# Expert results scattered to token order in the expert stages instead of gathered in the stage behind them

## The chip, the cores and the metric

The kernel runs on one core of a Trainium2 chip. The metric is the device time of one execution in microseconds, the median of the runs.

## The reference

The input x has 8 x 256 tokens of 256 numbers. Four blocks follow one another, each on a normalised input and added to x: cross attention, a transformer block (attention and a mixture of 8 experts, of which each token takes one), a second cross attention, and a mixture of 15 experts of which each token takes three:

```python
x = x + _L0_xattn_ref(_layernorm(x), ctx_768, ...)
x = x + _L0_ffn_ref(_layernorm(x), ...)      # attention, then one of 8 experts, hidden 1024
x = x + _L1_xattn_ref(_layernorm(x), ctx_768, ...)
x = x + _L1_ffn_ref(_layernorm(x), ...)

# inside _L1_ffn_ref: n = 2048 tokens, E = 15, K = 3, H = D = 256
shared = jax.nn.relu(xt @ sW1 + sb1) @ sW2 + sb2
probs = jax.nn.softmax(xt @ router_W + router_b, axis=-1)
top_p, top_i = jax.lax.top_k(probs, K)
cw = cw.at[jnp.arange(n)[:, None], top_i].set(top_p)
h = jax.nn.relu(jnp.einsum('nd,edh->neh', xt, eW1) + eb1)
ye = jnp.einsum('neh,ehd->ned', h, eW2) + eb2
routed = jnp.einsum('ned,ne->nd', ye, cw)
return (shared + routed).reshape(b, l, d)
```

## The kernel before

The kernel is a row of blocks, each of which ends on all engines before the next starts. Tokens lie 128 to a tile, 16 tiles. For each mixture a routing block gives every (token, choice) a slot in a list ordered by expert and padded to whole tiles of 128, and GpSimd scatters the token rows to their slots in DRAM with indirect DMAs of 128 rows (`zs`). The expert block takes the slots tile by tile (23 tiles in the first mixture, 62 in the second), with the weights of the tile's expert, and SyncE stores each result tile to DRAM as it lies (`ys`). The block behind it gathers the rows back into token order with indirect DMAs on GpSimd: 16 at the start of the second cross attention, and 48 in the last block, the join, where VectorE multiplies each by its gate, adds it to x, and SyncE stores x.

Of the kernel before, what the change touches and what calls it, by code (L numbers as in the profile page):

```python
# [29 lines left out]
I32 = mybir.dt.int32  # L30
# [21 lines left out]
NC = 16  # L52

# [43 lines left out]
def tile2(t, b):  # L97

    return t[:, bass.ds(b * (QT * D), QT * D)]

# [40 lines left out]
def build(nc, a, out):  # L141
    ctx = ExitStack()
    with ctx:
# [11 lines left out]
        m["z"] = sb("z_all", [P, NT * D])  # L155
        W1WORDS = E0 * KD * HID0
        m["w1"] = sb("w1_all", [P, W1WORDS])
# [13 lines left out]
        m["cw"] = sb("cw", [P, NT, E1 + 1])  # L171
        m["route"] = []
# [6 lines left out]
        m["zs0"] = scratch("zs0", [TILES0 * P, D])  # L179
        m["ys0"] = scratch("ys0", [TILES0 * P, D])  # L180
        m["zs1"] = scratch("zs1", [TILES1 * P, D])
        m["ys1"] = scratch("ys1", [TILES1 * P, D])
# [16 lines left out]
def cross0(nc, a, m):  # L199
# [256 lines left out]
    def zero_slots(pool):  # L456

        for name, tiles in (("zs0", TILES0), ("zs1", TILES1)):
            for t in range(0, tiles, NT):
                k = min(NT, tiles - t)  # L460
                pool.dma_start(m[name][t * P:(t + k) * P, :].rearrange("(t p) d -> p t d", p=P),
                               m["z"][:, 0:k * D].rearrange("p (t d) -> p t d", d=D))\
                    .then_inc(m["zero_fill"], 16)
# [24 lines left out]
    with nc.Block() as block:  # L488
# [29 lines left out]
        @block.gpsimd  # L518
        def _(pool):
            pool.memset(v1.rearrange("p a g w -> p (a g) w")[:, :, DH0:W], 1.0).then_inc(start, 1)  # L520
            pool.memset(v2.rearrange("p a g w -> p (a g) w")[:, :, DH0:W], 0.0).then_inc(start, 1)
            pool.memset(m["power"][:, :], -0.5).then_inc(start, 1)
            pool.memset(m["cw"][:, :, :], 1.0).then_inc(start, 1)
            pool.memset(m["z"][:, :], 0.0).then_inc(start, 1)
            pool.wait_ge(start, 5)
            turns(pool, pool_turn)

        @block.tensor
        def _(pe):
            pe.wait_ge(kv_in, 32)  # L530
            pe.wait_ge(start, 5)
            turns(pe, pe_turn)
# [22 lines left out]
def self0(nc, a, m):  # L555
# [244 lines left out]
    def dve_first_norm(dve, f):  # L800
        ln_apply(dve, ln[0], lambda q: tile1(x, f, q), lambda q: tile1(z, f, q), f).then_inc(y0_ready, 1)

    def dve_side(dve, s, b, par, pre, front, tail):
# [5 lines left out]
        if front and s == 0:  # L809
            ge(dve, y0_ready, f + 1)  # L810
            dve.memset(ln[1]["spare"], 0.0)
            ln_stats(dve, ln[1], lambda q: tile1(z, f, q), f)
        if front and s == 1:
            ln_variance(dve, ln[1], f)
        if front and s == 2:
            ge(dve, f_job, 4 * f - 3)
            ln_apply(dve, ln[1], lambda q: tile1(z, f, q), lambda q: xn[:, q, :], f).then_inc(xn_ready, 1)
# [18 lines left out]
        if tail and s == 8:  # L836
            ge(dve, t_job, 4 * t + 2)
            ge(dve, x_added, t)
            dve.tensor_tensor(y1, t_ps[:, :], tile2(z, t), ALU.add).then_inc(t_dve, 1)
# [28 lines left out]
    def pool_turn(pool, b, par, pre, front, heads, tail):  # L868
        f, t = b + 1, b - 1
        for s in range(n):  # L870
# [17 lines left out]
            if tail and s == 13:  # L888
                ge(pool, n2_ready, t + 1)
                pool.tensor_tensor(tmp, n2, w["ln2w"].unsqueeze(1).to_broadcast([P, QT, D]), ALU.mult).then_inc(t_pool, 1)  # L890
                ge(pool, t_pool, 2 * t + 1)
                pool.tensor_tensor(tile2(z, t).rearrange("p (q d) -> p q d", q=QT), tmp,
                                   w["ln2b"].unsqueeze(1).to_broadcast([P, QT, D]), ALU.add).then_inc(t_pool, 1)
# [42 lines left out]
    with nc.Block() as block:  # L936
# [12 lines left out]
        def _(pool):  # L949
# [4 lines left out]
            pool.nop().then_inc(ones_set, 1)  # L954
# [25 lines left out]
def route(nc, a, m, which):  # L980
# [25 lines left out]
    src = m["z"]  # L1006
# [14 lines left out]
    with nc.Block() as block:  # L1021
# [51 lines left out]
        def _(dve):  # L1073
# [6 lines left out]
            dve.wait_ge(m["route_in"], 16 * 8)  # L1080
            if which == 1:
# [25 lines left out]
            if which == 1:  # L1107
                step(dve.tensor_tensor(m["cw"][:, :, 0:E], oh[0],
                                       over_e(m["top_p"][:, 0, :]), ALU.mult))
                for k in (1, 2):  # L1110
                    step(dve.tensor_tensor(eq, oh[k], over_e(m["top_p"][:, k, :]), ALU.mult))
                    step(dve.tensor_tensor(m["cw"][:, :, 0:E], m["cw"][:, :, 0:E], eq, ALU.add))
            dve.wait_ge(rank_ready, 1)
# [41 lines left out]
        def _(pool):  # L1155
            pool.wait_ge(m["zero_fill"], 16 * 6)
            for k in range(top):
                pool.wait_ge(slots_ready, k + 1)
                for t in range(NT):
                    pool.indirect_dma_start(zs, bass.IndirectOffsetOnAxis(m["slots"][:, k, t:t + 1], 0),  # L1160
                                            src[:, t * D:(t + 1) * D], None).then_inc(sent, 16)
# [5 lines left out]
def moe(nc, a, m, which):  # L1167
# [7 lines left out]
    zt = cv.take(P, U, D)  # L1175
# [8 lines left out]
    else:  # L1184
# [4 lines left out]
    y_out = [sem(tag + f"y_out{i}") for i in range(U)]  # L1189
    t_full, zT_ready, h_full, hT_ready, y_full, y_ready = (  # L1190
        sem(tag + s) for s in ("t_full", "zT_ready", "h_full", "hT_ready", "y_full", "y_ready"))
    if which == 1:
# [104 lines left out]
    def dve_Y(dve, j, u, behind):  # L1297
# [3 lines left out]
        dve.tensor_copy(y[:, u, :], y_ps[u % 2][:, 0:D]).then_inc(y_ready, 1)  # L1301
# [17 lines left out]
    def store(sp, j, u):  # L1319
        sp.wait_ge(y_ready, j + 1)  # L1320
        sp.dma_start(ys[bass.ds(j * P, P), :], y[:, u, :]).then_inc(y_out[u], 16)
# [5 lines left out]
    def sp_step(sp, j, u, more):  # L1327
        if more:
            sp.wait_ge(t_full, j + AHEAD - U + 1)
            load(sp, j + AHEAD, (u + AHEAD) % U)  # L1330
            load_w1(sp, j + AHEAD, (u + AHEAD) % U)
        store(sp, j, u)
# [17 lines left out]
    def dve_step(dve, j, u, behind, e, left=4):  # L1350
# [4 lines left out]
    with nc.Block() as block:  # L1355
        @block.sync
        def _(sp):
# [8 lines left out]
            sp.wait_ge(t_full, 1)  # L1366
            load(sp, U, 0)
# [6 lines left out]
            for j in range(V * (TURNS - 1), tiles):  # L1374
                sp_step(sp, j, j % U, j + AHEAD < tiles)
            for u in range(U):
                sp.wait_ge(y_out[u], 16 * ((tiles + U - 1 - u) // U))
# [56 lines left out]
        def _(dve):  # L1434
            if which == 1:
                dve.wait_ge(m["we_in"], 16 * (2 * (B - 2) + 1))
            if which == 1:
                e = list(owners(mybir.EngineType.DVE, 0, 4)) + (tiles - 3) * [None]
                dve_G(dve, 0, 0, e[0])
                for j in range(tiles):  # L1440
                    if (j + 1) % 4 == 0 and j + 1 < tiles:
                        n = min(4, tiles - j - 1)
                        e[j + 1:j + 1 + n] = owners(mybir.EngineType.DVE, j + 1, n)
                    dve_step(dve, j, j % U, j >= U, e[j + 1], tiles - j)
                return
            e = owners(mybir.EngineType.DVE, 0, V + 1)
            dve_G(dve, 0, 0, e[0])
            for j in range(V):
                dve_step(dve, j, j % U, j >= U, e[j + 1])
            with dve.Fori(1, TURNS) as i:  # L1450
                e = owners(mybir.EngineType.DVE, i * V, V + 1)
                for u in range(V):
                    dve_step(dve, i * V + u, u % U, True, e[u + 1])
            e = list(owners(mybir.EngineType.DVE, V * TURNS, tiles - V * TURNS)) + [None]
            for j in range(V * TURNS, tiles):
                dve_step(dve, j, j % U, True, e[j + 1 - V * TURNS], tiles - j)
# [25 lines left out]
def cross1(nc, a, m):  # L1482
# [116 lines left out]
    def dve_turn(dve, b, par, first, second, third):  # L1599
# [5 lines left out]
        if first:  # L1605
            for i, group in enumerate(ROW_GROUPS):
                if f == group[0] if isinstance(f, int) else i == len(ROW_GROUPS) - 1:
                    ge(dve, row_in[i], 16 * QT * len(group))
# [36 lines left out]
    def rows(pool, i):  # L1645

        for t in range(ROW_GROUPS[i][0] * QT, (ROW_GROUPS[i][-1] + 1) * QT):
            pool.indirect_dma_start(got[:, t, :], None, m["ys0"],
                                    bass.IndirectOffsetOnAxis(m["slots"][:, 0, t:t + 1], 0)).then_inc(row_in[i], 16)

    def pool_turn(pool, b, par, first, second, third):
        if first:
            ln_power(pool, ln[0], b + 1)
        if isinstance(b, int) and b in (-1, 0):
            rows(pool, b + 3)
        if second:
# [3 lines left out]
            pool.tensor_copy(tile2(z, b), n3.rearrange("p q d -> p (q d)")).then_inc(z_kept, 1)  # L1660
# [12 lines left out]
    with nc.Block() as block:  # L1673
        @block.sync
        def _(sp):
            for dst, name in ((sw1, "sw1"), (sw2, "sw2"), (sb1, "sb1")):
# [14 lines left out]
        def _(pool):  # L1691
            pool.memset(v[:, :, D:D + 1], 1.0).then_inc(ones_set, 1)
            rows(pool, 0)
            rows(pool, 1)
# [20 lines left out]
def join1(nc, a, m, out):  # L1715

    got = Carve(m["w2"], m["W1WORDS"]).take(P, TOP1, NT, D)
    sem = m["sem"]

    groups = [range(0, 6), range(6, 10), range(10, 14), range(14, NT)]  # L1720
    row_in, joined, stored = [sem(f"j1_row_in{i}") for i in range(len(groups))], sem("j1_joined"), sem("j1_stored")
    x = m["x"]
    with nc.Block() as block:  # L1723
        @block.sync
        def _(sp):
            for b in range(B):
                sp.wait_ge(joined, (QT * TOP1) * (b + 1))
# [3 lines left out]
        @block.gpsimd  # L1731
        def _(pool):
            for i, group in enumerate(groups):
                for t in group:
                    for k in range(TOP1):
                        pool.indirect_dma_start(got[:, k, t, :], None, m["ys1"],  # L1736
                                                bass.IndirectOffsetOnAxis(m["slots"][:, k, t:t + 1], 0))\
                            .then_inc(row_in[i], 16)

        @block.vector  # L1740
        def _(dve):
            for i, group in enumerate(groups):
                dve.wait_ge(row_in[i], 16 * TOP1 * len(group))
                for t0 in range(group[0], group[-1] + 1, QT):
                    for k in range(TOP1):
                        tiles = [t for t in (t0, t0 + 1) if t in group]
                        for t in tiles:
                            if k:
                                dve.wait_ge(joined, TOP1 * t0 + len(tiles) * (k - 1) + (t - t0) + 1)
                            dve.scalar_tensor_tensor(x[:, t * D:(t + 1) * D], got[:, k, t, :], m["top_p"][:, k, t:t + 1],  # L1750
                                                     x[:, t * D:(t + 1) * D], ALU.mult, ALU.add).then_inc(joined, 1)
# [64 lines left out]
```

## Time and profile before

| | |
|---|---|
| time, median of 3 runs (range) | 1215.89 us (1214.99 to 1216.96) |
| the profiled execution, its own time | 1216.15 us |
| its span in the trace | 1214.3 us |
| busy share of the span | PE 78%, PEld 66%, DVE 45%, ACT 36%, POOL 26% |
| first expert block to the next block's start | 598 to 781.5 us, 23 tiles |
| second expert block, first transpose to last result copy | 996.0 to 1138.8 us, 62 tiles |
| in 1000 to 1139 us: DVE L1292 x124, L1301 x62 | 37.9 and 26.2 us busy |
| the join | 1141.7 to 1214.3 us |

PE is TensorE, PEld its weight loads, DVE VectorE, ACT ScalarE, POOL GpSimd, SP SyncE. Times in the trace are microseconds from the start of the span; L and a number is a line of the kernel.

### The profile page before, as it was taken

What the parts mean: (1) busy time and instruction counts of PE and PEld (TensorE: products, weight loads), DVE (VectorE), ACT (ScalarE), POOL (GpSimd) and SP (SyncE); (2) the same over time, 40 slices, a digit from 0 to 9 for tenths busy, and PEclk for the clock granted to TensorE, in tenths of its full rate; (3) what the DMA queues carried; (4) which work ended last, traced back from release to release, by engine and by line L of the source; (5) the groups of instructions that cost most, each with busy time, mean ns of one, the idle gap of its engine ahead of it and who ended that gap; (6) DMA issues with size and microseconds to landing.
All of it is one profiled execution on the core that took longest, in us unless ns stands there. A gap on an engine that the chain in (4) does not pass through costs nothing. (4 is left out here: it accounts for less than half of the span.)

```text
span 1214.3 us, 22945 instructions
## 1 busy us (share of the span) xinstructions
PE 943.1 (78%) x7896; PEld 798.0 (66%) x7897; DVE 543.6 (45%) x1380; ACT 442.2 (36%) x994; POOL 316.0 (26%) x322
## 2 busy tenths in 40 slices
PE   7999999855889798885099999789978419999400
PEld 4677777744778687884089999668866218888300
DVE  2565566634888777884000000134645104444223
ACT  3554444404776676782011112123332003333100
POOL 2200000012355444453500000151113730000376
PEclk9999999977898998896589999878989859999755
DMA  6290000033333322221485554143201223334233
GB/s 209 67 323 8 8 1 0 1 143 92 93 88 93 93 67 79 74 59 74 171 289 180 191 184 134 57 151 101 99 1 48 104 83 105 121 115 122 89 119 121
DMA packets 83768, 126.18 MB, mean 104 GB/s; under 512 B 10672, under 2 KB 67008, under 8 KB 79584
## 3 DMA queue, kind: packets, MB, share of 16 engines
q1 hardware_dynamic: 73552, 95.84, 24.7%
q0 software_dynamic: 8960, 27.93, 7.1%
q10 hardware_dynamic: 1168, 1.21, 0.3%
q8 instruction: 59, 0.97, 0.3%
q14 instruction: 29, 0.24, 0.1%
HBM read 82.74 MB, written 42.21 MB: 103 GB/s over the span
## 5 line engine op out<-in xcount | busy, mean ns | idle before, releaser
L1261 PE MATMUL bank<-w_all,r_all 128*128 x616 | 146.9, 380 | 0.0
L722 ACT ACTIVATE r_all<-bank,r_all 128x256 f32<-128x256 f32 x256 | 108.7, 482 | 56.5 <-DVE r_all L773 55.8
L1301 DVE COPY r_all<-bank 128x256 f32<-128x256 f32 x85 | 36.0, 423 | 198.5 <-PE bank L1261 192.7
L1261 PEld LDWEIGHTS bank<-w_all,r_all 128*128 128x128 f32 x616 | 110.6, 190 | 12.0 <-issue 0.4
L1736 POOL DMA_INDIRECT w_all<-ys,slots x48 | 51.5, 1073 | 169.3 <-PEq L1723 155.0
L773 DVE TENSOR_REDUCE r_all<-bank 128x2 f32<-128x512 f32 x128 | 86.3, 681 | 13.8 <-PE bank L610 13.4
L1268 ACT COPY r_all<-bank 128x256 f32<-128x256 f32 x85 | 31.8, 374 | 165.1 <-PE bank L1207 161.7
L620 PE MATMUL bank<-ident,r_all 128*128 128x128 f32 x512 | 89.7, 304 | 2.6 <-issue 2.0
L1227 PE MATMUL bank<-r_all,w_all 128*128 128x128 f32 x736 | 88.3, 279 | 4.4 <-DMA w_all<-in_w 4.4
L1207 PE MATMUL bank<-ident,r_all 128*128 128x128 f32 x170 | 34.3, 285 | 72.4 <-issue 70.5
L1227 PEld LDWEIGHTS bank<-r_all,w_all 128*128 128x128 f32 x736 | 86.4, 196 | 4.9 <-issue 4.8
L1292 DVE TENSOR_SCALAR r_all<-bank,r_all 128x128 f32<-128x128 f32 x124 | 37.9, 346 | 112.8 <-PE bank L1252 112.7
L779 POOL TENSOR_TENSOR r_all<-r_all 128x512 f16<-128x512 f32 x64 | 76.3, 1193 | 45.2 <-ACT r_all L729 45.2
L610 PE MATMUL bank<-w_all 96*128 96x256 bf16 x256 | 55.7, 305 | 39.7 <-ACT r_all L722 30.1
L729 ACT COPY r_all<-bank 128x512 f32<-128x512 f32 x128 | 76.1, 595 | 18.4 <-PE bank L620 17.8
L1207 PEld LDWEIGHTS bank<-ident,r_all 128*128 128x128 f32 x170 | 22.9, 145 | 84.8 <-DMA r_all<-zs 42.7
L138 POOL TENSOR_TENSOR r_all<-r_all,power 128x2 f32<-128x2 f32 x32 | 22.3, 698 | 213.4 <-DVE r_all L120 212.7
L640 PEld LDWEIGHTS bank<-r_all 128*128 128x128 bf16 (+1 forms) x2048 | 72.8, 99 | 5.5 <-issue 2.3
L1160 POOL DMA_INDIRECT zs<-z_all,slots x64 | 61.7, 964 | 53.8 <-DVEq L1127 34.9
L620 PEld LDWEIGHTS bank<-ident,r_all 128*128 128x128 f32 x512 | 70.9, 159 | 4.1 <-ACT r_all L722 0.8
L1277 ACT ACTIVATE r_all<-bank 128x512 f32<-128x512 f32 x46 | 25.0, 594 | 131.8 <-PE bank L1261 120.5
L640 PE MATMUL bank<-r_all 128*128 128x17 bf16 (+1 forms) x2048 | 72.1, 172 | 0.6 <-POOL r_all L779 0.6
(186 smaller groups left out, 1818.3 us busy)
## 6 DMA issues: line engine op xcount, KB each, us to landing
w_all<-in_w SPq DMA_DIRECT2D x31, 1024.0 KB, 5.0
r_all<-zs SPq DMA_DIRECT2D x85, 128.0 KB, 2.1
ys<-r_all SPq DMA_DIRECT2D x85, 128.0 KB, 1.7
zs<-z_all POOLq DMA_DIRECT2D x4, 2048.0 KB, 20.1
w_all<-in_ew SPq DMA_DIRECT2D x12, 640.0 KB, 5.0
w_all<-k_parts SPq DMA_DIRECT2D x16, 384.0 KB, 4.2
q_parts<-w_all SPq DMA_DIRECT2D x24, 128.0 KB, 2.3
k_parts<-w_all SPq DMA_DIRECT2D x8, 384.0 KB, 2.6
```

What stands on the lines that cost most here:

```text
L610: ins = pe.matmul(s_ps[h % 2][:, q * S:(q + 1) * S], qS[:, h, q * P:(q + 1) * P], kS[:, h, :], start=True, stop=True)
L620: ins = pe.transpose(pt_ps[h % 2][:, at:at + P], p[:, h % 2, q, kt * P:(kt + 1) * P], ident[:, :])
L640: ins = pe.matmul(o, lhsT, v[:, par, kt * H1 + h, :], start=(k == 0), stop=(k == 4 * QT - 1))
L722: ins = act.activation(p[:, h % 2, q, :], s_ps[h % 2][:, q * S:(q + 1) * S], ACT.Exp, bias=nmax[:, h % 2, q:q + 1])
L729: act.copy(pT[:, h % 4, :], pt_ps[h % 2][:, :]).then_inc(pt_ev, 1)
L773: dve.tensor_reduce(nmax[:, h % 2, :], s_ps[h % 2][:, :].rearrange("p (q k) -> p q k", q=QT), AX, ALU.max, negate=True).then_inc(max_done, 1)
L779: eng.tensor_tensor(p2[:, h % 4, :], pT[:, h % 4, :], p1[:, h % 4, :, :, 1].rearrange("p k n -> p (k n)"), ALU.subtract).then_inc(done, 1)
L1160: pool.indirect_dma_start(zs, bass.IndirectOffsetOnAxis(m["slots"][:, k, t:t + 1], 0), src[:, t * D:(t + 1) * D], None).then_inc(sent, 16)
L1207: ins = pe.transpose(t_ps[:, k * P:(k + 1) * P], zt[:, u, k * P:(k + 1) * P], m["ident"][:, :])
L1227: ins = pe.matmul(ps[1 + 2 * p + i // 4][:, i % 4 * P:(i % 4 + 1) * P], w1u[:, u, k, i * P:(i + 1) * P], zT[:, p, k, :], start=(k == 0), s ...
L1261: ins = pe.matmul(y_ps[p][:, 0:D], hT[:, p, i, :], w2[:, bass.ds(e * (MK * D) + i * D, D)], start=(i == 0), stop=(i == MK - 1))
L1736: pool.indirect_dma_start(got[:, k, t, :], None, m["ys1"], bass.IndirectOffsetOnAxis(m["slots"][:, k, t:t + 1], 0))\
```

## The change

Every row that a routing block scatters becomes longer: 256 numbers of the token, then 16 integers that hold its destination and, in the second mixture, 16 gates, one of each per expert. `z` gets these columns (288 words a token), `cw` becomes a part of it. In the expert blocks VectorE copies the destination (and the gate, at the column of the tile's expert) out of each loaded tile, multiplies the result by the gate in the second mixture, and GpSimd scatters the result tile to the row of its token with an indirect DMA, in plane k of `ys` for choice k; padding rows go to a plane that nobody reads. The next block loads `ys` with plain DMAs: 4 in the second cross attention, 24 in the join, shared by SyncE and ScalarE, where VectorE adds two tiles at a time.

```diff
+def number_rows(pool, m, base):
+    return pool.iota(m["dest"], [[1, NT], [0, 16]], base=base, channel_multiplier=NT)
...
-        m["z"] = sb("z_all", [P, NT * D])
+        m["z"] = sb("z_all", [P, NT, ZW])
...
-        m["zs1"] = scratch("zs1", [TILES1 * P, D])
-        m["ys1"] = scratch("ys1", [TILES1 * P, D])
+        m["zs1"] = scratch("zs1", [TILES1 * P, ZW])
+        m["ys1"] = scratch("ys1", [4 * B * S, D])
...
# route
+                step(dve.scalar_tensor_tensor(eq, oh[2], 2.0, oh[1], ALU.mult, ALU.add))
+                step(dve.scalar_tensor_tensor(eq, eq, float(B * S), over_e(m["tokens"][:, :]), ALU.mult, ALU.add))
+                step(dve.tensor_copy(m["dest"][:, :, 0:E], eq))
...
                     pool.indirect_dma_start(zs, bass.IndirectOffsetOnAxis(m["slots"][:, k, t:t + 1], 0),
-                                            src[:, t * D:(t + 1) * D], None).then_inc(sent, 16)
+                                            src[:, t, 0:width], None).then_inc(sent, 16)
...
# expert blocks
-        dve.tensor_copy(y[:, u, :], y_ps[u % 2][:, 0:D]).then_inc(y_ready, 1)
+        if which == 0:
+            dve.tensor_copy(y[:, u, :], y_ps[u % 2][:, 0:D]).then_inc(y_ready, 1)
+        else:
+            dve.tensor_scalar(y[:, u, :], y_ps[u % 2][:, 0:D], m["gate"][:, j:j + 1], None, ALU.mult).then_inc(y_ready, 1)
+
+    def dve_meta(dve, j, u, e):
+        dve.wait_ge(z_in[u], 16 * ((j - u) // U) + 16 if isinstance(j, int) else j * (16 // U) + (16 - 16 // U * u))
+        if which == 1:
+            dve.tensor_copy(m["gate"][:, j:j + 1], zt[:, u, bass.ds(e + GATE, 1)])
+        dve.tensor_copy(m["to"][:, bass.ds(j, 1)], zt[:, u, bass.ds(e + DEST, 1)].bitcast(I32)).then_inc(meta_ready, 1)
...
-    def store(sp, j, u):
-        sp.wait_ge(y_ready, j + 1)
-        sp.dma_start(ys[bass.ds(j * P, P), :], y[:, u, :]).then_inc(y_out[u], 16)
+    def store(pool, j, u):
+        pool.wait_ge(y_ready, j + 1)
+        pool.indirect_dma_start(ys, bass.IndirectOffsetOnAxis(m["to"][:, j:j + 1], 0), y[:, u, :], None).then_inc(y_out[u], 16)
...
             sp.wait_ge(t_full, j + AHEAD - U + 1)
+            sp.wait_ge(meta_ready, j + AHEAD - U + 1)
             load(sp, j + AHEAD, (u + AHEAD) % U)
             load_w1(sp, j + AHEAD, (u + AHEAD) % U)
-        store(sp, j, u)
...
-    def dve_step(dve, j, u, behind, e, left=4):
+    def dve_step(dve, j, u, behind, e, e_meta, left=4):
+        if left > 3:
+            dve_meta(dve, j + 3, (u + 3) % U, e_meta)
...
# second cross attention
-        for t in range(ROW_GROUPS[i][0] * QT, (ROW_GROUPS[i][-1] + 1) * QT):
-            pool.indirect_dma_start(got[:, t, :], None, m["ys0"],
-                                    bass.IndirectOffsetOnAxis(m["slots"][:, 0, t:t + 1], 0)).then_inc(row_in[i], 16)
+        ts = slice(ROW_GROUPS[i][0] * QT, (ROW_GROUPS[i][-1] + 1) * QT)
+        sp.dma_start(got[:, ts, :], m["ys0"][0:B * S, :].rearrange("(p t) d -> p t d", t=NT)[:, ts, :]).then_inc(row_in[i], 16)
...
# join
+    planes = m["ys1"].rearrange("(k p t) d -> k p t d", p=P, t=NT)
+    def rows(eng, b, k):
+        ts = slice(b * QT, (b + 1) * QT)
+        eng.dma_start(got[:, k, ts, :], planes[k, :, ts, :]).then_inc(row_in[b][0], 16)
...
-        @block.gpsimd
-        def _(pool):
-            for i, group in enumerate(groups):
-                for t in group:
-                    for k in range(TOP1):
-                        pool.indirect_dma_start(got[:, k, t, :], None, m["ys1"],
-                                                bass.IndirectOffsetOnAxis(m["slots"][:, k, t:t + 1], 0))\
-                            .then_inc(row_in[i], 16)
+        @block.scalar
+        def _(act):
+            for b in range(B):
+                rows(act, b, 1)
+                if b % 2 == 1:
+                    rows(act, b, 2)
...
+                    dve.tensor_tensor(tile2(x, b), tile2(x, b), got[:, k, b * QT:(b + 1) * QT, :]
+                                      .rearrange("p t d -> p (t d)"), ALU.add).then_inc(joined, 1)
```

## Rows read from the trace of the kernel before

**Rows 1.** Groups, 1141 to 1214.3 us: busy us, mean ns | idle before, releasers.

```profile
L1736 POOL DMA_INDIRECT w_all<-ys,slots x48 | 51.5, 1073 | 169.3 <-PEq L1723 155.0 <-issue 14.3
L1750 DVE SCALAR_TENSOR_TENSOR x_all<-w_all,top_p,x_all 128x256 f32<-128x256 f32 x48 | 19.4, 477 | 53.7 <-DMA w_all<-ys,slots 53.7
```

**Rows 2.** DMA queues, same stretch: packets, MB, share of 16 engines.

```profile
q0 software_dynamic: 2304, 6.29, 30.0%
q1 hardware_dynamic: 1152, 2.10, 7.7%
```

**Rows 3.** Timeline at block borders: start, us, instruction [idle before <-releaser].

```profile
787.58 0.69 DVE L1609 TENSOR_TENSOR x_all<-x_all,r_all 128x512 f32<-128x512 f32 x1 [8.33 <-DMA r_all<-ys,slots]
...
985.80 0.96 POOL L1160 DMA_INDIRECT zs<-z_all,slots  x1 [0.30 <-issue]
992.60 0.35 SPq L1359 DMA_DIRECT2D r_all<-in_eb1T  x1
...
1138.40 0.42 DVE L1301 COPY r_all<-bank 128x256 f32<-128x256 f32 x1 [0.68 <-PE bank L1261]
1141.73 0.97 POOL L1736 DMA_INDIRECT w_all<-ys,slots  x1 [154.96 <-PEq L1723]
```

More of the change, by code:

```diff
@@ L52 @@
 NC = 16
+DEST, GATE, ZW, ZW0 = D, D + 16, D + 32, D + 8
 class Chain:
@@ L99, in tile2, with ztile2, ztile1 @@
     return t[:, bass.ds(b * (QT * D), QT * D)]
+def ztile2(z, b):
+    return z[:, bass.ds(b * QT, QT), 0:D]
+def ztile1(z, b, q):
+    return z[:, bass.ds(b * QT + q, 1), 0:D].rearrange("p o d -> p (o d)")
+def number_rows(pool, m, base):
+    return pool.iota(m["dest"], [[1, NT], [0, 16]], base=base, channel_multiplier=NT)
 def tile1(t, b, q):
@@ L154, in build @@
         m["x"] = sb("x_all", [P, NT * D])
-        m["z"] = sb("z_all", [P, NT * D])
+        m["z"] = sb("z_all", [P, NT, ZW])
+        m["tokens"] = sb("tokens", [P, NT])
         W1WORDS = E0 * KD * HID0
-        m["w1"] = sb("w1_all", [P, W1WORDS])
+        m["w1"] = sb("w1_all", [P, E1 * (KD * HID1 + M1 * D)])
         m["w2"] = sb("w2_all", [P, W1WORDS])
@@ L170, in build @@
         m["top_p"] = sb("top_p", [P, TOP1, NT])
-        m["cw"] = sb("cw", [P, NT, E1 + 1])
-        m["route"] = []
+        m["cw"] = m["z"][:, :, GATE:GATE + 16]
+        m["dest"] = m["z"][:, :, DEST:DEST + 16].bitcast(I32)
+        m["to"], m["gate"] = sb("to", [P, TILES1], I32), sb("gate", [P, TILES1])
+        m["route"], m["row_in"] = [], []
         for i, (e, tiles) in enumerate(((E0, TILES0), (E1, TILES1))):
@@ L178, in build @@
         m["k_parts"] = nc.dram_tensor("k_parts", [2, 6, DH1, H1 // 2, 2 * S], BF16, kind="Internal").ap()
-        m["zs0"] = scratch("zs0", [TILES0 * P, D])
-        m["ys0"] = scratch("ys0", [TILES0 * P, D])
-        m["zs1"] = scratch("zs1", [TILES1 * P, D])
-        m["ys1"] = scratch("ys1", [TILES1 * P, D])
+        m["zs0"] = scratch("zs0", [TILES0 * P, ZW0])
+        m["ys0"] = scratch("ys0", [4 * B * S, D])
+        m["zs1"] = scratch("zs1", [TILES1 * P, ZW])
+        m["ys1"] = scratch("ys1", [4 * B * S, D])
         for s in ("const_in", "w2_in", "w_self_in", "zero_fill", "we_in", "route_in"):
@@ L456, in zero_slots @@
     def zero_slots(pool):
-        for name, tiles in (("zs0", TILES0), ("zs1", TILES1)):
+        for name, tiles, width in (("zs0", TILES0, ZW0), ("zs1", TILES1, ZW)):
             for t in range(0, tiles, NT):
@@ L461, in zero_slots @@
                 pool.dma_start(m[name][t * P:(t + k) * P, :].rearrange("(t p) d -> p t d", p=P),
-                               m["z"][:, 0:k * D].rearrange("p (t d) -> p t d", d=D))\
-                    .then_inc(m["zero_fill"], 16)
+                               m["z"][:, 0:k, 0:width]).then_inc(m["zero_fill"], 16)
     def pool_turn(pool, b, par, front, heads, tail):
@@ L522, in _ @@
             pool.memset(m["power"][:, :], -0.5).then_inc(start, 1)
-            pool.memset(m["cw"][:, :, :], 1.0).then_inc(start, 1)
-            pool.memset(m["z"][:, :], 0.0).then_inc(start, 1)
-            pool.wait_ge(start, 5)
+            pool.memset(m["z"][:, :, 0:D], 0.0).then_inc(start, 1)
+            pool.memset(m["cw"], 1.0).then_inc(start, 1)
+            number_rows(pool, m, TOP1 * B * S).then_inc(start, 1)
+            pool.wait_ge(start, 6)
             turns(pool, pool_turn)
@@ L530, in _ @@
             pe.wait_ge(kv_in, 32)
-            pe.wait_ge(start, 5)
+            pe.wait_ge(start, 6)
             turns(pe, pe_turn)
@@ L800, in dve_first_norm @@
     def dve_first_norm(dve, f):
-        ln_apply(dve, ln[0], lambda q: tile1(x, f, q), lambda q: tile1(z, f, q), f).then_inc(y0_ready, 1)
+        ln_apply(dve, ln[0], lambda q: tile1(x, f, q), lambda q: ztile1(z, f, q), f).then_inc(y0_ready, 1)
     def dve_side(dve, s, b, par, pre, front, tail):
@@ L811, in dve_side @@
             dve.memset(ln[1]["spare"], 0.0)
-            ln_stats(dve, ln[1], lambda q: tile1(z, f, q), f)
+            ln_stats(dve, ln[1], lambda q: ztile1(z, f, q), f)
         if front and s == 1:
@@ L816, in dve_side @@
             ge(dve, f_job, 4 * f - 3)
-            ln_apply(dve, ln[1], lambda q: tile1(z, f, q), lambda q: xn[:, q, :], f).then_inc(xn_ready, 1)
+            ln_apply(dve, ln[1], lambda q: ztile1(z, f, q), lambda q: xn[:, q, :], f).then_inc(xn_ready, 1)
         if front and s == 6:
@@ L838, in dve_side @@
             ge(dve, x_added, t)
-            dve.tensor_tensor(y1, t_ps[:, :], tile2(z, t), ALU.add).then_inc(t_dve, 1)
+            dve.tensor_tensor(y1.rearrange("p (q d) -> p q d", q=QT), t_ps[:, :].rearrange("p (q d) -> p q d", q=QT),
+                              ztile2(z, t), ALU.add).then_inc(t_dve, 1)
         if tail and s == 9:
@@ L891, in pool_turn @@
                 ge(pool, t_pool, 2 * t + 1)
-                pool.tensor_tensor(tile2(z, t).rearrange("p (q d) -> p q d", q=QT), tmp,
+                pool.tensor_tensor(ztile2(z, t), tmp,
                                    w["ln2b"].unsqueeze(1).to_broadcast([P, QT, D]), ALU.add).then_inc(t_pool, 1)
@@ L953, in _ @@
             pool.wait_ge(m["zero_fill"], 16 * 6)
-            pool.nop().then_inc(ones_set, 1)
+            number_rows(pool, m, 0).then_inc(ones_set, 1)
             ln_power(pool, ln[0], 0)
@@ L1005, in route @@
     zs = m[f"zs{which}"]
-    src = m["z"]
+    src, width = m["z"], (ZW0, ZW)[which]
     if which == 1:
@@ L1080, in _ @@
             dve.wait_ge(m["route_in"], 16 * 8)
+            if which == 0:
+                dve.tensor_copy(m["tokens"][:, :], m["dest"][:, :, 0])
             if which == 1:
@@ L1174, in moe @@
     cv = Carve(m["r"], m["RW"])
-    zt = cv.take(P, U, D)
+    ZR = (ZW0, ZW)[which]
+    zt = cv.take(P, U, ZR)
     zT = cv.take(P, 2, KD, P)
@@ L1189, in moe @@
     y_out = [sem(tag + f"y_out{i}") for i in range(U)]
+    m["row_in"] += [(z_in[u], 16 * ((tiles + U - 1 - u) // U)) for u in range(U)]
     t_full, zT_ready, h_full, hT_ready, y_full, y_ready = (
         sem(tag + s) for s in ("t_full", "zT_ready", "h_full", "hT_ready", "y_full", "y_ready"))
+    meta_ready = sem(tag + "meta_ready")
     if which == 1:
@@ L1300, in dve_Y @@
             dve.wait_ge(y_out[u], (j - u) * (16 // U))
-        dve.tensor_copy(y[:, u, :], y_ps[u % 2][:, 0:D]).then_inc(y_ready, 1)
+        if which == 0:
+            dve.tensor_copy(y[:, u, :], y_ps[u % 2][:, 0:D]).then_inc(y_ready, 1)
[6 more added lines that the diff above has]
+        dve.tensor_copy(m["to"][:, bass.ds(j, 1)], zt[:, u, bass.ds(e + DEST, 1)].bitcast(I32)).then_inc(meta_ready, 1)
     def load(sp, j, u):
@@ L1366, in _ @@
             sp.wait_ge(t_full, 1)
+            sp.wait_ge(meta_ready, 1)
             load(sp, U, 0)
@@ L1375, in _ @@
                 sp_step(sp, j, j % U, j + AHEAD < tiles)
+        @block.gpsimd
+        def _(pool):
+            for j in range(tiles):
+                store(pool, j, j % U)
             for u in range(U):
-                sp.wait_ge(y_out[u], 16 * ((tiles + U - 1 - u) // U))
+                pool.wait_ge(y_out[u], 16 * ((tiles + U - 1 - u) // U))
         @block.tensor
@@ L1437, in _ @@
             if which == 1:
-                e = list(owners(mybir.EngineType.DVE, 0, 4)) + (tiles - 3) * [None]
+                e = list(owners(mybir.EngineType.DVE, 0, 4)) + tiles * [None]
+                for j in range(3):
+                    dve_meta(dve, j, j, e[j])
                 dve_G(dve, 0, 0, e[0])
                 for j in range(tiles):
[L1441 to L1444, printed above, removed]
+                    if (j + 3) % 4 == 0 and j + 3 < tiles:
+                        n = min(4, tiles - j - 3)
+                        e[j + 3:j + 3 + n] = owners(mybir.EngineType.DVE, j + 3, n)
+                    dve_step(dve, j, j % U, j >= U, e[j + 1], e[j + 3], tiles - j)
                 return
-            e = owners(mybir.EngineType.DVE, 0, V + 1)
-            dve_G(dve, 0, 0, e[0])
+            for j in range(3):
+                dve_meta(dve, j, j, 0)
             for j in range(V):
-                dve_step(dve, j, j % U, j >= U, e[j + 1])
+                dve_step(dve, j, j % U, j >= U, None, 0)
             with dve.Fori(1, TURNS) as i:
-                e = owners(mybir.EngineType.DVE, i * V, V + 1)
                 for u in range(V):
-                    dve_step(dve, i * V + u, u % U, True, e[u + 1])
-            e = list(owners(mybir.EngineType.DVE, V * TURNS, tiles - V * TURNS)) + [None]
+                    dve_step(dve, i * V + u, u % U, True, None, 0)
             for j in range(V * TURNS, tiles):
-                dve_step(dve, j, j % U, True, e[j + 1 - V * TURNS], tiles - j)
+                dve_step(dve, j, j % U, True, None, 0, tiles - j)
 def cross1_weights(m):
@@ L1607, in dve_turn @@
                 if f == group[0] if isinstance(f, int) else i == len(ROW_GROUPS) - 1:
-                    ge(dve, row_in[i], 16 * QT * len(group))
+                    ge(dve, row_in[i], 16)
             dve.tensor_tensor(tile2(x, f), tile2(x, f), got[:, bass.ds(f * QT, QT), :].rearrange("p q d -> p (q d)"),
@@ L1643, in dve_turn, with rows @@
             ln_apply(dve, ln[1], lambda q: tile1(x, b, q), lambda q: n3[:, q, :], b).then_inc(n3_ready, 1)
-    def rows(pool, i):
-        for t in range(ROW_GROUPS[i][0] * QT, (ROW_GROUPS[i][-1] + 1) * QT):
-            pool.indirect_dma_start(got[:, t, :], None, m["ys0"],
-                                    bass.IndirectOffsetOnAxis(m["slots"][:, 0, t:t + 1], 0)).then_inc(row_in[i], 16)
+    def rows(sp, i):
+        ts = slice(ROW_GROUPS[i][0] * QT, (ROW_GROUPS[i][-1] + 1) * QT)
+        sp.dma_start(got[:, ts, :], m["ys0"][0:B * S, :].rearrange("(p t) d -> p t d", t=NT)[:, ts, :]).then_inc(row_in[i], 16)
     def pool_turn(pool, b, par, first, second, third):
@@ L1653, in pool_turn @@
             ln_power(pool, ln[0], b + 1)
-        if isinstance(b, int) and b in (-1, 0):
-            rows(pool, b + 3)
         if second:
@@ L1659, in pool_turn @@
             pool.tensor_tensor(pool_spare, m["power"][:, 0:1], m["power"][:, 0:1], ALU.mult)
-            pool.tensor_copy(tile2(z, b), n3.rearrange("p q d -> p (q d)")).then_inc(z_kept, 1)
+            pool.tensor_copy(ztile2(z, b), n3).then_inc(z_kept, 1)
     def turns(eng, turn):
@@ L1675, in _ @@
         def _(sp):
+            for i in range(len(ROW_GROUPS)):
+                rows(sp, i)
             for dst, name in ((sw1, "sw1"), (sw2, "sw2"), (sb1, "sb1")):
@@ L1692, in _ @@
             pool.memset(v[:, :, D:D + 1], 1.0).then_inc(ones_set, 1)
-            rows(pool, 0)
-            rows(pool, 1)
             turns(pool, pool_turn)
@@ L1718, in join1 @@
     sem = m["sem"]
-    groups = [range(0, 6), range(6, 10), range(10, 14), range(14, NT)]
-    row_in, joined, stored = [sem(f"j1_row_in{i}") for i in range(len(groups))], sem("j1_joined"), sem("j1_stored")
+    planes = m["ys1"].rearrange("(k p t) d -> k p t d", p=P, t=NT)
+    row_in = m["row_in"]
+    joined, stored = sem("j1_joined"), sem("j1_stored")
     x = m["x"]
+    def rows(eng, b, k):
+        ts = slice(b * QT, (b + 1) * QT)
+        eng.dma_start(got[:, k, ts, :], planes[k, :, ts, :]).then_inc(row_in[b][0], 16)
     with nc.Block() as block:
@@ L1726, in _ @@
             for b in range(B):
-                sp.wait_ge(joined, (QT * TOP1) * (b + 1))
+                rows(sp, b, 0)
+                if b % 2 == 0:
+                    rows(sp, b, 2)
+            for b in range(B):
+                sp.wait_ge(joined, TOP1 * (b + 1))
                 sp.dma_start(out[:, b * QT * D:(b + 1) * QT * D], tile2(x, b)).then_inc(stored, 16)
             sp.wait_ge(stored, 16 * B)
-        @block.gpsimd
-        def _(pool):
-            for i, group in enumerate(groups):
-                for t in group:
-                    for k in range(TOP1):
-                        pool.indirect_dma_start(got[:, k, t, :], None, m["ys1"],
-                                                bass.IndirectOffsetOnAxis(m["slots"][:, k, t:t + 1], 0))\
-                            .then_inc(row_in[i], 16)
+        @block.scalar
+        def _(act):
+            for b in range(B):
+                rows(act, b, 1)
+                if b % 2 == 1:
+                    rows(act, b, 2)
         @block.vector
         def _(dve):
[L1742 to L1751, printed above, removed]
+            for b in range(B):
+                dve.wait_ge(row_in[b][0], row_in[b][1] + 16 * TOP1)
+                for k in range(TOP1):
+                    if k:
+                        dve.wait_ge(joined, TOP1 * b + k)
+                    dve.tensor_tensor(tile2(x, b), tile2(x, b), got[:, k, b * QT:(b + 1) * QT, :]
+                                      .rearrange("p t d -> p (t d)"), ALU.add).then_inc(joined, 1)
 def kernel(**inputs):
```

## The prediction

> Two places matter. In the last stage GpSimd bounds the kernel: the join starts at 1141.7 us, once the last expert tile is out, and 48 gathers of 1.07 us with 0.3 us of issue between them [rows 1] take about 66 of the 73 us to the end; VectorE has 53.7 us of idle time waiting for their rows. The data itself is small: 6.29 MB took 30.0% of the 16 queues' time over 73.3 us, or 22 us of full DMA, and the 2.10 MB of output another 5.6 us [rows 2].
>
> The change removes the gathers. The 24 plain loads need no GpSimd, so the join becomes bound by DMA: about 2 us to the first landing, 22 + 6 us of transfers, about 2 us for the last adds and the tail of the last store, some 31 us where 73 stood. That is 42 us less.
>
> Moved into the expert stages: one scatter per tile on GpSimd, 0.95 + 0.30 us. A tile of the second stage takes 2.3 us and TensorE sets that, so GpSimd, idle there now, keeps up; the two small copies per tile on VectorE fit in its 1.1 us of idle time per tile. What shows is the last scatter of each stage: a scatter of 985.80 let the next block start only at 992.60, where the plain store after 1138.40 let it start at 1141.73 [rows 3]; I charge 3 us for each of the two stages. At the start of the second cross attention the first add came at 787.58 after 8.33 us of waiting for gathers [rows 3]; a plain load should bring it 3 us sooner, and the queue of gathers behind it goes from GpSimd, 2 us more. The three extra VectorE operations of the routing end before the ranks arrive. Rows of 1,152 bytes for 1,024 should leave the scatters bound by GpSimd.
>
> Sum: 1215.9 - 42 + 6 - 5 = 1175 us.
>
> The strongest way to slower: the scatters of the expert stages, or the wider ones of the routing, take not 1.25 but about 3 us each when rows, loads and weights share the queues; 62 tiles at 3.0 us for 2.3 cost 43 us and 64 wider scatters at another 0.3 us cost 19 us, in all about 1237 us.
>
> I predict 1175 us, between 1165 and 1189. Faster by over 0.2%: 0.94; within 0.2%: 0.02; slower by over 0.2%: 0.04.

## The result and the profile after

The changed kernel takes 1170.55 us (median; 1167.28 to 1173.16) where the kernel before took 1215.49 us beside it: a ratio of 0.9625, 95% interval 0.9606 to 0.9645, so 43 to 48 us less. The profiled execution took 1167.28 us, with a span of 1165.5 us for 1214.3.

The join, from the groups of the changed kernel in 1139 to 1165.5 us (busy us, mean ns | idle before, releasers), answers to [rows 1]:

```profile
L1798 DVE TENSOR_TENSOR x_all<-x_all,w_all 128x512 f32<-128x512 f32 x24 | 16.1, 690 | 15.6 <-DMA w_all<-ys 15.1
```

Its DMA queues and issues in the same stretch (packets, MB, share of 16 engines; then count, KB each, median us to landing) answer to [rows 2]:

```profile
DMA packets 4608, 8.39 MB, mean 317 GB/s; under 512 B 512, under 2 KB 512, under 8 KB 4608
...
q1 hardware_dynamic: 2880, 5.24, 54.5%
q10 hardware_dynamic: 1728, 3.15, 33.2%
...
w_all<-ys SPq DMA_DIRECT2D x12, 256.0 KB, 7.8
w_all<-ys ACTq DMA_DIRECT2D x12, 256.0 KB, 7.7
out<-x_all SPq DMA_DIRECT2D x8, 256.0 KB, 6.2
```

The timeline of the end, from the last two scatters of the second expert block on (start, us, instruction, idle before):

```profile
1130.42 0.96 POOL L1358 DMA_INDIRECT ys<-r_all,to  x1 [0.48 <-DVE r_all L1331]
...
1131.68 0.96 POOL L1358 DMA_INDIRECT ys<-r_all,to  x1 [0.31 <-DMA ys<-r_all,to]
1139.71 6.71 SPq L1770 DMA_DIRECT2D w_all<-ys  x12
1139.72 7.04 ACTq L1770 DMA_DIRECT2D w_all<-ys  x12
1144.52 2.14 DVE L1798 TENSOR_TENSOR x_all<-x_all,w_all 128x512 f32<-128x512 f32 x3 [13.30 <-DMA w_all<-ys]
...
1148.10 2.14 DVE L1798 TENSOR_TENSOR x_all<-x_all,w_all 128x512 f32<-128x512 f32 x3 [1.44 <-DMA w_all<-ys]
1150.60 12.41 DVE L1798 TENSOR_TENSOR x_all<-x_all,w_all 128x512 f32<-128x512 f32 x18 [0.36 <-DMA w_all<-ys]
```

The join is 25.8 us long (1139.71 to 1165.5) for 72.6 (1141.73 to 1214.3). GpSimd is gone from it; the DMA queues work for 88% of it, and the last 18 adds follow one another without a gap. But 7.1 us pass between the end of the last scatter instruction (1132.64) and the first load. No engine has a row in them, and the DMA queues move data only until about 1134.2, the rows of that last scatter; from there to 1139.70 they move nothing.

The borders ahead of it, in the same view, answer to [rows 3]:

```profile
779.05 0.96 POOL L1358 DMA_INDIRECT ys<-r_all,to  x1 [2.49 <-DVE r_all L1329]
783.94 1.77 SPq L1693 DMA_DIRECT2D r_all<-ys  x4
...
787.03 0.69 DVE L1654 TENSOR_TENSOR x_all<-x_all,r_all 128x512 f32<-128x512 f32 x1 [8.25 <-DMA r_all<-ys]
...
978.16 0.96 POOL L1184 DMA_INDIRECT zs<-z_all,slots  x1 [0.30 <-issue]
985.01 0.36 SPq L1398 DMA_DIRECT2D r_all<-in_eb1T  x1
```

The second expert block itself is as long as it was: from the load of `eb1T` (985.01; 992.60 before) to the end of the last result copy (1131.21; 1138.82) 146.2 us in both. In its rows GpSimd keeps up: of its 94.1 us of idle time 18.6 lie before the first scatter and 75.5 between the scatters. VectorE has idle time left after two more copies per tile, of the gate and of the destination (groups of 992 to 1139.5 us, which leave out the copies of the first three tiles):

```profile
L1358 POOL DMA_INDIRECT ys<-r_all,to x62 | 59.4, 958 | 94.1 <-DVE r_all L1331 93.8 <-DMA ys<-r_all,to 0.3
L1319 DVE TENSOR_SCALAR r_all<-bank,r_all 128x128 f32<-128x128 f32 x124 | 37.9, 346 | 39.3 <-PE bank L1279 36.9 <-issue 2.0
L1338 DVE COPY to<-r_all 128x1 int32 x59 | 8.6, 146 | 0.0
```

The two spans add up like this:

| stretch | before | after | difference |
|---|---|---|---|
| last result copy of the first expert block to the next block's start | 2.3 | 5.2 | +2.9 |
| from there to the first add of the cross attention | 6.1 | 3.1 | -3.0 |
| first add to the last logits of that block | 116.0 | 108.4 | -7.5 |
| last result copy of the second expert block to the join | 2.9 | 8.5 | +5.6 |
| the join | 72.6 | 25.8 | -46.8 |
| the rest, as a sum | | | 0.0 |
| span | 1214.3 | 1165.5 | -48.8 |

In the rest the first expert block begins 0.3 us later and is 0.8 us shorter, and the second routing is 0.5 us longer; executions of kernels that are the same there differ by as much.

### The profile page after: what moved, and what is told of

It reads as the page before. It is cut to its first block and busy times, and to the rows that moved or that the text cites. A ratio compares the mean times of both kernels' runs of the same rounds, so it can differ in the third digit from the quotient of the medians.

```text
span 1165.5 us, 23057 instructions
## 1 busy us (share of the span) xinstructions
PE 939.4 (81%) x7896; PEld 795.2 (68%) x7897; DVE 557.6 (48%) x1506; ACT 442.0 (38%) x994; POOL 330.6 (28%) x345
## 5 line engine op out<-in xcount | busy, mean ns | idle before, releaser
L1358 POOL DMA_INDIRECT ys<-r_all,to x85 | 81.4, 957 | 254.5 <-DVE r_all L1329 160.4
L1329 DVE COPY r_all<-bank 128x256 f32<-128x256 f32 x23 | 9.8, 424 | 160.9 <-PE bank L1288 160.9
L261 PE MATMUL bank<-w_all 96*128 96x256 f32 (+1 forms) x256 | 62.2, 394 | 7.2 <-DMA w_all<-in_wv 6.1
```

The costliest lines, as they stand in the source:

```text
L261: ins = pe.matmul(bank[:, i * S:(i + 1) * S], w[:, k, (mt + i) * P:(mt + i + 1) * P], xT[:, k, :], start=(k == 0), stop=(k == kn - 1))
L1358: pool.indirect_dma_start(ys, bass.IndirectOffsetOnAxis(m["to"][:, j:j + 1], 0), y[:, u, :], None).then_inc(y_out[u], 16)
```

## Experiments: what held the join

**Half the bytes per gather.** The kernel before; each gather brings rows of 512 bytes, and VectorE adds half rows.

```diff
-                        pool.indirect_dma_start(got[:, k, t, :], None, m["ys1"],
+                        pool.indirect_dma_start(got[:, k, t, 0:D // 2], None, m["ys1"].rearrange("r (h d) -> (r h) d", h=2),
```

> The kernel before, but each of the join's 48 gathers brings rows of 512 bytes (it takes them from other places of the results) and VectorE adds only those halves, so that half of the routed sum is left out. Theory (GpSimd's issue bounds the join): a gather still costs 0.95 to 1.1 us plus 0.3 us of issue, and the join still takes 70 to 73 us, about 1214 us in all. Rival (the scattered rows themselves, 6.29 MB in pieces of 1 KB, bound it): half the bytes take the join to about 40 to 50 us and the kernel to about 1190 us.

Measured, in one execution: 1211.74 us, the join 69.1 us (1140.82 to 1209.9). The groups in 1139 to 1212 us:

```profile
L1736 POOL DMA_INDIRECT w_all<-ys,slots x48 | 49.0, 1021 | 169.6 <-PEq L1723 155.2 <-issue 14.3
L1750 DVE SCALAR_TENSOR_TENSOR x_all<-w_all,top_p,x_all 128x128 f32<-128x128 f32 x48 | 13.0, 344 | 56.6 <-DMA w_all<-ys,slots 56.6
```

Half the bytes took 3.5 us off a join of 72.6: a little under the 70 to 73 us of the theory, far above the 40 to 50 of the rival. The median gather takes 0.95 us and 0.3 us of issue with 512 bytes a row as with 1,024. The means, 1.02 and 1.07 us, are higher through a few long gathers, all of them beside a run of VectorE's adds. Two rows of the kernel before (timeline, 1164 to 1176 us):

```profile
1165.77 7.21 DVE L1750 SCALAR_TENSOR_TENSOR x_all<-w_all,top_p,x_all 128x256 f32<-128x256 f32 x18 [26.94 <-DMA w_all<-ys,slots]
...
1169.75 4.05 POOL L1736 DMA_INDIRECT w_all<-ys,slots  x1 [0.30 <-issue]
```

and two of the one with half rows:

```profile
1164.68 4.82 DVE L1750 SCALAR_TENSOR_TENSOR x_all<-w_all,top_p,x_all 128x128 f32<-128x128 f32 x18 [26.76 <-DMA w_all<-ys,slots]
...
1167.21 3.11 POOL L1736 DMA_INDIRECT w_all<-ys,slots  x1 [0.30 <-issue]
```

In both the long gather ends 0.8 us after VectorE's run does, and so it is at the two later runs of 12 adds in each trace. Why it waits no run here was made to show. Such gathers cost 6.0 us of the old join and 3.6 us of this one. So the shorter adds, and not the fewer bytes, account for most of the 3.5 us: 2.5 us less of long gathers, and 0.8 us less for the last six adds. What held the join was one GpSimd instruction after the other.

**The plain loads in smaller pieces.** The changed kernel with 48 loads of 1 KB rows for 24 of 2 KB.

```diff
-        ts = slice(b * QT, (b + 1) * QT)
-        eng.dma_start(got[:, k, ts, :], planes[k, :, ts, :]).then_inc(row_in[b][0], 16)
+        for t in range(b * QT, (b + 1) * QT):
+            eng.dma_start(got[:, k, t, :], planes[k, :, t, :]).then_inc(row_in[b][0], 16)
```

> The changed kernel with the join's loads split into 48 of 128 rows of 1 KB, 24 on each of the two queues, where it had 24 of 2 KB. Theory (what counted was that no GpSimd instruction stands behind each load): 48 issues of 0.43 us on two queues take about 11 us, and the join stays at 26 to 29 us. Rival (the gain came from pieces of 2 KB for 1 KB): the load takes the 22 us of DMA time that the gathers took for the same bytes, the join 31 to 36 us.

Measured, in one execution: 1172.55 us, the join 28.1 us (1142.57 to 1170.7). Its DMA in 1142 to 1171 us:

```profile
DMA packets 8064, 8.39 MB, mean 289 GB/s; under 512 B 896, under 2 KB 7040, under 8 KB 8064
...
w_all<-ys SPq DMA_DIRECT2D x24, 128.0 KB, 5.2
w_all<-ys ACTq DMA_DIRECT2D x24, 128.0 KB, 5.3
```

With pieces as small as those of the gathers the join is 2.3 us longer. The three traces with loads of 2 KB have joins of 24.8, 25.8 and 26.6 us, so the pieces cost a few microseconds at most and are not where 46.8 us came from. Together the two runs rule out the bytes and the pieces: loads of 1 KB rows on the queues of SyncE and ScalarE are fast, and gathers of half the bytes on GpSimd are still slow. Plain loads issued by GpSimd were not tried, so the runs do not separate the indirect DMA from the engine that issues it.

## Experiments: the two halves of the change

**Only the second mixture scatters.** The changed kernel; in the first mixture SyncE stores plainly and GpSimd gathers in the cross attention, as before.

```diff
+        if which == 0:
+            store_plain(sp, j, u)       # sp.dma_start(ys[bass.ds(j * P, P), :], y[:, u, :])
...
-            for i in range(len(ROW_GROUPS)):
-                rows(sp, i)
...
+            rows(pool, 0)               # indirect_dma_start, one per tile of 128 rows
+            rows(pool, 1)
...
+        if isinstance(b, int) and b in (-1, 0):
+            rows(pool, b + 3)
```

> The changed kernel with the first mixture as before: its 23 result tiles are stored plainly by SyncE and GpSimd gathers 16 times in the second cross attention. Theory (the removed gathers of the join are the cause, less a longer border between the second expert block and the join): the join takes 26 us for 72.6, the border 8.5 us for 2.9, so 41 us less than before: about 1174.5 us. The rival, that the first mixture's half brings a large part (the trace of the changed kernel has 7.7 us less before the second expert block begins, against one profiled execution of each), wants 1175 here too but a gain of 7 us in the run with the first mixture alone; if those 7.7 us were only the clock of that one execution, this kernel comes out level with the changed one, near 1170.

Measured: 1174.06 us for 1216.57 beside it, ratio 0.9651 (0.9629 to 0.9673), so 42.5 us less, as the theory had it (1174.5); the join 24.8 us, the wait ahead of it 7.0 us after the last scatter.

**Only the first mixture scatters.** The changed kernel with the plain stores of the second expert block, the 48 gathers and the gates in the join as before.

```diff
+        if which == 1:
+            store_plain(sp, j, u)
...
+                        pool.indirect_dma_start(got[:, k, t, :], None, m["ys1"],
+                                                bass.IndirectOffsetOnAxis(m["slots"][:, k, t:t + 1], 0))\
+                            .then_inc(row_in[i], 16)
```

> The changed kernel with the second mixture as before: plain stores by SyncE, 48 gathers in the join and the gates applied there; only the first mixture scatters its results and the cross attention loads them plainly. If the first mixture's half is worth what the two traces show, the kernel takes about 1208 us (7 to 8 us less than before); if the shorter cross attention of the trace was the clock of one execution, 1213 to 1216 us. The join should show 72 to 73 us again.

Measured: 1213.01 us for 1216.57, ratio 0.9974 (0.9959 to 0.9989), so 3.6 us less. That is 5 us above the 1208 us that the two traces promised, and at the edge of the 1213 to 1216 us expected if the short cross attention of the changed kernel's trace was the clock of one execution. The join took 71.4 us, and it began 2.9 us after the last result copy, where scatters had made it 8.5. The halves add up: 42.5 + 3.6 = 46.1 us, for 43 to 48 of the whole.

The traces also tell where the first mixture's part comes from. In the run that kept the first mixture's gathers, the second batch of normalisation waits for GpSimd, which has eight gathers in its queue (timeline of GpSimd, 800 to 820 us; VectorE's variance had been ready at 808.16, after a row that starts at 807.99 and lasts 0.17):

```profile
802.59 1.01 POOL L1703 DMA_INDIRECT r_all<-ys,slots  x1 [0.19 <-issue]
...
811.44 0.95 POOL L1703 DMA_INDIRECT r_all<-ys,slots  x1 [0.30 <-issue]
812.40 0.73 POOL L153 TENSOR_TENSOR w_all<-w_all,power 128x2 f32<-128x2 f32 x1
```

The power operation comes 4.2 us late. TensorE then has less to do: it is busy for 0.65 and 0.98 us of the two stretches of 2 us from 812.60 on, where in the changed kernel it is busy for 1.47 and 1.91 us from 813.00 on. Its granted clock, which had risen to 2.4 GHz (1.00) by then, falls to 1.2 GHz (0.50) from 816.60 to 820.60, and to 0.72 on average of the 12 us from 810.60. The windows of that run (us, busy us and instructions of PE, PEld, DVE, ACT, POOL, granted clock, DMA share, GB/s), with the same stretches after the first add of the cross attention in the changed kernel behind them:

```profile
798.60:810.60 12.00, 10.00 (x50) 8.42 (x49) 6.15 (x23) 3.57 (x8) 6.90 (x8) 1.00 0.57 180
810.60:822.60 12.00, 9.60 (x39) 7.70 (x38) 4.19 (x14) 3.60 (x8) 3.66 (x6) 0.72 0.44 157
```

```profile
799.00:811.00 12.00, 10.03 (x51) 8.44 (x50) 6.79 (x25) 3.57 (x8) 1.52 (x3) 1.00 0.39 128
811.00:823.00 12.00, 11.38 (x62) 9.94 (x61) 6.97 (x26) 4.55 (x10) 2.27 (x6) 1.00 0.38 127
```

From one add of attended rows to the next of its kind the run with gathers takes 14.8 us where the power operation is late and 14.1 us in the pass behind it, of which a part has the lower clock; the changed kernel takes 11.9 us for each. So the wait of 4.2 us cost 5.2 us. Another 1.7 us are lost behind the last of these adds, where the clock of this run is lower again; the kernel before does not lose them, so they are not the gathers' doing as far as the traces tell.

The time from the first add to the last logits of that block was 116.0, 115.4 and 115.4 us in the three traces with gathers, and 111.0, 111.6, 108.4 and 108.6 us in the four with plain loads. The plain loads bring 4 to 8 us, of which the profiled execution of the changed kernel caught the most: in the two slower traces with plain loads the granted clock dips too, to 0.86 on average of 12 us. So part of the spread goes with the clock of the execution.

## Experiment: the wait at the end of an expert block

**More scatters in the block.** The changed kernel; every second tile of the second expert block is scattered once more, to a tensor that nobody reads.

```diff
+    twice = [2, 1, 2, 1] if which == 1 else [1, 1, 1, 1]
...
-        pool.indirect_dma_start(ys, bass.IndirectOffsetOnAxis(m["to"][:, j:j + 1], 0), y[:, u, :], None).then_inc(y_out[u], 16)
+        for to in [ys] + [m["ys2"]] * (twice[u] - 1):
+            pool.indirect_dma_start(to, bass.IndirectOffsetOnAxis(m["to"][:, j:j + 1], 0), y[:, u, :], None).then_inc(y_out[u], 16)
```

> The changed kernel, where every second tile of the second expert block is scattered once more, to a tensor that nobody reads: 93 indirect DMAs in the block for 62, the last tile of all with a single one. The border is the time from the end of the last scatter instruction to the first DMA of the next block: 3.3, 3.9, 5.9 and 7.1 us in the four blocks of the changed kernel that end on 16, 23, 48 and 62 indirect DMAs. Theory (GpSimd spends about 0.08 us per indirect DMA of the block before the block can end): 9.5 to 9.8 us with 93. Rival (the border is the landing of the last scatter and a fixed cost of this block): 7.0 to 7.2 us as now. The tiles themselves should stay at 2.3 us each, since two scatters of 1.25 us in one tile and one in the next average 1.9 us.

Measured, in one execution: 1173.34 us. The expert block took 147.5 us, 1.3 us more than the 146.2 of the changed kernel; the tiles did not quite stay as they were. The timeline at the border:

```profile
1133.12 0.96 POOL L1360 DMA_INDIRECT ys<-r_all,to  x1 [0.30 <-DMA ys<-r_all,to]
1134.38 0.96 POOL L1360 DMA_INDIRECT ys<-r_all,to  x1 [0.30 <-issue]
1144.94 1.28 SPq L1773 DMA_DIRECT2D w_all<-ys  x3
```

From the end of the last scatter, 1135.34, to the first load 9.6 us pass, as the theory said:

| indirect DMAs in the block | 16 | 23 | 48 | 62 | 93 |
|---|---|---|---|---|---|
| us from the last one's end to the next block | 3.3 | 3.9 | 5.9 | 7.1 | 9.6 |

That is 0.082 us for each of the 31 more, (9.60 - 7.07) / 31, and 0.083 between 16 and 62. A scatter lands after a median of 2.4 to 2.5 us in every block of the changed kernel and in this one of 93, so landing does not grow with the count. What GpSimd does in that time no trace shows.

## Why the prediction was right

**What held the old join.** The forecast was that 48 gathers on GpSimd, one after the other, bounded a join of 73 us, and that the bytes were small beside them. That is the main cause of the result. With plain loads on the queues of SyncE and ScalarE the join took 25.8 us for 72.6: 46.8 us, against 44.9 us between the medians of the whole kernels. In the old kernel, gathers of half the bytes still left a join of 69.1 us. In the new one, plain loads cut into pieces of 1 KB, those of the gathers, took 28.1 us. So neither the bytes nor the size of the pieces held it. With the second mixture's scatter alone the kernel was 42.5 us faster, with the first mixture's alone 3.6 us. One part of the 73 us the forecast read as a flat 1.07 us a gather: the median gather takes 0.95 us, and 6.0 us of their 51.5 us come from a few gathers beside VectorE's adds. The longest took 4.05 us, and at each of three runs of adds the longest gather ended 0.8 us after the run. The new join has no GpSimd instruction that could wait so. Plain loads issued by GpSimd were not tried, so indirect DMA and issuing engine are not told apart.

The Trainium skill says the same of the paths, in "DMA: Bandwidth & Descriptors", section "SWDGE vs HWDGE vs iDMA": on GpSimd software computes the descriptors, while the DMAs of SyncE and ScalarE have theirs written by hardware. By the Trainium skill, "Perfetto Trace Analysis", section "DMA Instruction — SWDGE (GPSIMD)", the profiled length of such an instruction is the writing of descriptors and not the transfer. The traces agree: 128 rows cost GpSimd a median of 0.95 to 0.96 us at 512, 1,024 and 1,152 bytes alike, and landed a median of 2.4 to 2.8 us after issue.

**What the work cost where it went.** The forecast was that one scatter per tile fits under TensorE's time in the expert block. It does: that block took 146.2 us before and after, with 62 scatters of 0.96 us and 75.5 us of idle time of GpSimd between them. The two small copies per tile on VectorE, 0.15 us each, fit too. The routing's scatters of longer rows stayed at 0.96 us, and the three more VectorE operations of the routing cost nothing that shows, as forecast: the second routing took 88.6 and 89.1 us in two executions without them and 88.8 to 89.1 in five with them. The forecast's way to slower, scatters of about 3 us each on shared queues, did not come: the longest scatter of results took 0.963 us.

**The size of the new join.** The forecast was 31 us: 2 us to the first landing, 22 us of transfer for the 6.29 MB at the speed of the gathers, 6 us for the output and 2 us for the end, which add up to 32. It took 25.8. The mis-sized term is the transfer: counted as the forecast counts it, as the time of all 16 DMA engines, loads and output took 23.2 us (87.7% of 26.5) and not 28. In the middle of the join (1141 to 1157 us) the plain loads and the first stores moved 357 GB/s and from 1157 to 1163 us 383 GB/s, where the forecast's 28 us for 8.39 MB come to 300. The first store was issued at 1146.69 us, while loads still came in. And that the join becomes bound by DMA holds only for its first half: the last 18 adds, 0.69 us each, run back to back for 12.4 us, so VectorE sets the second half. With the second mixture's scatter alone all 24 adds of the join ran so, in 16.7 us.

The Trainium skill, "DMA: Bandwidth & Descriptors", section "Bandwidth", has 425 GB/s for loads of 16 MB issued by GpSimd on one core with its neighbour idle. The 357 to 383 GB/s of this join, loads from two other engines with stores among them, lie below that.

**The wait at the block borders.** The forecast charged 3 us for each of the two expert blocks that now end on a scatter. The first cost 2.9 us (from the last result copy to the next block 5.2 us for 2.3). The second cost 5.6: its results were done at 1131.21 us, and the join could start only at 1139.71, where plain stores had needed 2.9 us, in the kernel before and again with the plain stores put back in this block alone. This step failed by being taken as a constant. The old profile already held both numbers: 3.2 us after a block of 16 scatters (597.30 to 600.54) and 5.8 us after one of 48 (986.76 to 992.60). From the end of the last scatter to the next block the wait was 7.1 us after 62 of them, and 9.6 us with 31 more put into the same block. So the cost is about 0.08 us for each scatter of the block, on top of 2 us; what it is spent on no trace shows.

**The cross attention.** The forecast had 3 us from the earlier first rows and 2 us from a GpSimd free of gathers. The first was met: from the block's start to the first add 3.1 us for 6.1. The second was too small: from the first add to the last logits the traces show 115.4 to 116.0 us with gathers and 108.4 to 111.6 without. With the first mixture's gathers put back, they kept a power operation of the normalisation waiting for 4.2 us, and TensorE's granted clock then fell from 1.00, which is 2.4 GHz, to 0.50, which is 1.2 GHz, for some 7 us: 0.72 on average of 12 us that hold this stretch. The wait and the slower pass behind it cost 5.2 us. In the profiled execution of the changed kernel the clock stayed at 1.00 there; in two other executions with plain loads it dipped to 0.86 over 12 us, and they were 2.4 to 3.2 us slower in this block. The forecast had no term for the clock.

Together: 42 us forecast for the join against 46.8, 6 us lost at the borders against 8.5, 5 us won in the cross attention against 10.5 in the profiled execution. That one is the fastest of the four; by the medians of the kernel with the first mixture's scatter alone the cross attention won about 6.5 us (3.6 and the 2.9 lost at its border). Each miss is a few microseconds. Join and cross attention gave more than forecast and the borders took more, so the misses cancel in part, and that part of the nearness is luck: the forecast was 1175 us and the kernel took 1170.55.

## What to carry to other kernels

Where a stage is a row of indirect DMAs on GpSimd, count instructions and not bytes: here 128 rows cost 1.25 us with the issue, at 512 bytes as at 1,152, and more where VectorE adds beside them. Move them under a stage that another engine bounds with time to spare per tile (2.3 us a tile here), and leave plain loads for the end. Then look at how that stage ends: the block behind it starts later by an amount that grows with the scatters in it, and the waits at the other borders of the old profile show it.

## What the runs showed of the hardware that was not expected

- A block that ends on indirect DMAs of GpSimd holds up the next by 3.3, 3.9, 5.9, 7.1 and 9.6 us with 16, 23, 48, 62 and 93 of them, although a scatter lands 2.4 to 2.5 us after its issue. The second cross attention of the kernel before, with 16 gathers, the last of them 89 us before its end, shows no such wait (its last row ends at 903.78, the next block's first DMA starts at 904.05). Whether it takes scatters, or a recent one, was not tried.
- A wait of 4.2 us on GpSimd's queue cost more than itself: in the run that kept the first mixture's gathers the granted clock fell to 0.50 for some 7 us behind it, and the two passes took 5.2 us longer than in the changed kernel.
- An indirect gather of GpSimd that meets a run of VectorE's adds can last until the run is over: 4.05, 1.67 and 1.68 us for the usual 0.95 beside runs of 18, 12 and 12 adds, and 3.11, 1.53 and 1.53 us where the adds were half as wide, each time ending 0.8 us after the run. The 62 scatters of the second expert block stayed at 0.96 us beside VectorE's work there.
